# Loop operands of the first two tiles loaded one stage earlier, and the last stores awaited at their use

## What was changed

The buffers of the loop (mtc, kvt, qt, pt) and their semaphores are made ahead of both stages. SyncE of the projection stage issues the loads of tiles 0 and 1, after pair 6 and after a wait for the store of the first inverses (st_m). The last stores of N and P count on semaphores of their own (end_n, end_p), which the end of the projection block doesn't wait for; they are awaited in the loop stage, where last_n is loaded, and ahead of the load of tile 14. The load of last_n moves from the end of the projection block to the start of the loop block. The loop's SyncE loads mtc of tile c just ahead of kvt of tile c, where it was that of tile c + 1, and stores last_m at c == 7, where it was c == 6. To make room, nw and ptw lie in memory that w_up[4] takes later, lane_n and lane_m in that of pjh and pjl.

```diff
+        bridge = ctx.enter_context(ExitStack())
+        DEEP = 2
+        spare = w_up[4][:, E - 3:E, :].rearrange("p e n -> p (e n)").bitcast(f32)
+        nw = [spare[:, u * C:(u + 1) * C].rearrange(...) for u in range(2)]
+        ptw = [spare[:, 2 * (u + 1) * C:2 * (u + 2) * C].rearrange(...) for u in range(2)]
+        mtc, kvt, qt, pt = ...  # as in the loop stage before, DEEP buffers each
+        end_n, end_p = (ctx.enter_context(nc.semaphore(n)) for n in ("end_n", "end_p"))
+        def load_inverse(eng, c):
+            eng.dma_start(mtc[c % DEEP]..., d_mt[c, :, :]).then_inc(ld_m[c % DEEP], 16)
+        # load_kv, load_q, load_p in the same way
...
@@ projection stage, SyncE
                             sp.dma_start(d_n[ds(2 * b + j, 1), :, :]..., nw[j]...)
-                                .then_inc(st_n[j], 16)
+                                .then_inc(st_n[j] if b + 1 < B else end_n, 16)
                             sp.dma_start(d_pt[ds(2 * b + j, 1), :, :]..., ptw[j]...)
-                                .then_inc(st_pt[j], 16)
+                                .then_inc(st_pt[j] if b + 1 < B else end_p, 16)
                     for b in range(B):
                         step(b, b % 2, b // 2, ...)
...
                         if b == 6:
                             sp.wait_ge(s_inv, ONE + 2 * (CH - 1))
                             store_lanes(sp, lane_m, 0, st_m)
-                    for j in range(2):
-                        sp.wait_ge(st_n[j], ONE + 16 * B)
-                    load_lanes(sp, last_n, 1, last_ld)
+                            sp.wait_ge(st_m, ONE + 16 * HS)
+                            for c in range(DEEP):
+                                load_inverse(sp, c)
+                                load_kv(sp, c)
+                                load_q(sp, c)
+                                load_p(sp, c)
                     sp.wait_ge(s_wo, ONE + 16)
                     for u in range(2):
                         sp.wait_ge(st_kv[u], ONE + 16 * (B // 2))
-                        sp.wait_ge(st_pt[u], ONE + 16 * B)
+                        sp.wait_ge(st_pt[u], ONE + 16 * (B - 1))
+                        sp.wait_ge(st_n[u], ONE + 16 * (B - 1))
                         sp.wait_ge(st_q[u], ONE + 16 * (B // 2))
-                    sp.wait_ge(st_m, ONE + 16 * HS)
@@ loop stage, SyncE
-                    inverse_in(0)
-                    for c in range(NC):
-                        v = c % DEEP
-                        if c == 6:
+                    sp.wait_ge(end_n, 32)
+                    load_lanes(sp, last_n, 1, last_ld)
+                    for c in range(DEEP, NC):
+                        if c == 7:
                             sp.wait_ge(last_inv, 2 * (CH - 1))
                             store_lanes(sp, last_m, QT - 1, last_st)
-                        if c + 1 < NC:
-                            inverse_in(c + 1)
+                        if c == NT // 2:
+                            sp.wait_ge(last_st, 16 * HS)
+                        if c == NC - 2:
+                            sp.wait_ge(end_p, 32)
+                        sp.wait_ge(mb_done, c - DEEP + 1)
+                        load_inverse(sp, c)
+                        ...  # then kvt, qt, pt of tile c, with the waits of before
@@ loop stage, VectorE
                     def expert_low(i):
+                        if i == 0:
+                            dve.wait_ge(end_n, 32)
+                            dve.wait_ge(end_p, 32)
```

More of the change, by code:

```diff
@@ L107, in program @@
         ps = ctx.enter_context(nc.psum_tensor("ps", [128, 8, 512], f32))
-        last_n = sb("last_n", [128, CH, LH, CH])
-        last_m = sb("last_m", [128, CH, LH, CH])
-        prod = sb("prod", [128, LH * CH * CH // 4])
+        w_up = [sb(f"w_up{k}", [128, E, HID], f16) for k in range(5)]
+        pjh = sb("pjh", [128, E, HB * C], f16)
+        pjl = sb("pjl", [128, E, HB * C], f16)
+        u32 = mybir.dt.uint32
+        CK, CT, CP = 0, 1, 2
+        take = sb("take", [128, ST], u32)
+        give = sb("give", [128, ST], u32)
@@ new lines, in program @@
+        bpw = sb("bpw", [2, E, C], f16)
+        ones = sb("ones", [128, TP], f16)
+        ident16 = sb("ident16", [128, TP], f16)
+        xb = [sb(f"xb{u}", [66, WIDE], f16) for u in range(2)]
+        g1 = sb("g1", [128, NT])
+        g2 = sb("g2", [128, NT])
+        owner = sb("owner", [1, SL], mybir.dt.int32)
+        count16 = sb("count16", [128, TP], f16)
+        tile16 = sb("tile16", [128, 2 * NT], f16)
+        gth = sb("gth", [HC + 1, 2, E], f16)
+        gtl = sb("gtl", [HC + 1, 2, E], f16)
@@ new lines, in program, with sbb @@
+        gts = sb("gts", [HC + 1, 2, E])
+        bq = sb("bq", [64, E * (HID + C) // 64])
+        bqh = sb("bqh", [64, E * (HID + C) // 64], f16)
+        bql = sb("bql", [64, E * (HID + C) // 64], f16)
+        tri = sb("tri", [128, TP], f16)
+        bridge = ctx.enter_context(ExitStack())
+        def sbb(name, shape, dt=f32):
+            return bridge.enter_context(nc.sbuf_tensor(name, shape, dt))
+        DEEP = 2
+        last_n = sbb("last_n", [128, CH, LH, CH])
+        last_m = sbb("last_m", [128, CH, LH, CH])
@@ new lines, in program @@
+        prod = sbb("prod", [128, LH * CH * CH // 4])
+        spare = w_up[4][:, E - 3:E, :].rearrange("p e n -> p (e n)").bitcast(f32)
+        nw = [spare[:, u * C:(u + 1) * C].rearrange("p (a r i) -> p a r i", a=3, r=4) for u in range(2)]
+        ptw = [spare[:, 2 * (u + 1) * C:2 * (u + 2) * C].rearrange("p (a r i) -> p a r i", a=3, r=4) for u in range(2)]
+        mtc = [sbb(f"mtc{v}", [128, H, CH]) for v in range(DEEP)]
+        kvt = [sbb(f"kvt{v}", [128, H, 2 * D]) for v in range(DEEP)]
@@ L113, in program @@
+        qt = [sbb(f"qt{v}", [128, H, D]) for v in range(DEEP)]
+        pt = [sbb(f"pt{v}", [128, H, 2 * CH]) for v in range(DEEP)]
+        ld_m, ld_kv, ld_q, ld_p = ([ctx.enter_context(nc.semaphore(f"{n}{v}")) for v in range(DEEP)]
+                                   for n in ("ld_m", "ld_kv", "ld_q", "ld_p"))
+        end_n, end_p = (ctx.enter_context(nc.semaphore(n)) for n in ("end_n", "end_p"))
         last_ld = ctx.enter_context(nc.semaphore("last_ld"))
@@ L128, in store_lanes, with load_kv, load_q, load_p @@
                               lanes[LP * g:LP * g + LP, :, :, :].rearrange("p i h j -> p i (h j)")).then_inc(done, 16)
+        def load_inverse(eng, c):
+            eng.dma_start(mtc[c % DEEP][:, :, :].rearrange("p h i -> p (h i)"), d_mt[c, :, :]).then_inc(ld_m[c % DEEP], 16)
+        def load_kv(eng, c):
+            eng.dma_start(kvt[c % DEEP][:, :, :].rearrange("p h d -> p (h d)"), d_kv[c, :, :]).then_inc(ld_kv[c % DEEP], 16)
+        def load_q(eng, c):
+            eng.dma_start(qt[c % DEEP][:, :, :].rearrange("p h d -> p (h d)"), d_q[c, :, :]).then_inc(ld_q[c % DEEP], 16)
+        def load_p(eng, c):
+            eng.dma_start(pt[c % DEEP][:, :, :].rearrange("p h i -> p (h i)"), d_pt[c, :, :]).then_inc(ld_p[c % DEEP], 16)
         def eliminate(eng, math, lane_n, lane_m, m, done, first):
@@ L199, in program @@
             gm = sbm("gm", [128, 3, 4, 2 * CH])
[L200 to L203, removed]
+            lane_n, lane_m = (half[:, :, :].rearrange("p e n -> p (e n)")[:, 0:2 * LH * CH * CH].bitcast(f32)
+                              .rearrange("p (i h j) -> p i h j", i=CH, h=LH) for half in (pjh, pjl))
             t_ready, t_added, tT_filled, tT_out = sem("t_ready"), sem("t_added"), sem("tT_filled"), sem("tT_out")
@@ L266, in step @@
                             sp.dma_start(d_n[ds(2 * b + j, 1), :, :].rearrange("t p c -> (t p) c"),
-                                         nw[j][:, :, :, :].rearrange("p a r i -> p (a r i)")).then_inc(st_n[j], 16)
+                                         nw[j][:, :, :, :].rearrange("p a r i -> p (a r i)")).then_inc(st_n[j] if b + 1 < B else end_n, 16)
                             sp.dma_start(d_pt[ds(2 * b + j, 1), :, :].rearrange("t p c -> (t p) c"),
-                                         ptw[j][:, :, :, :].rearrange("p a r i -> p (a r i)")).then_inc(st_pt[j], 16)
+                                         ptw[j][:, :, :, :].rearrange("p a r i -> p (a r i)")).then_inc(st_pt[j] if b + 1 < B else end_p, 16)
                     store_kvq(0, 0, 0)
@@ L638, in program @@
         held_by[0] = ctx
[L640 to L662, removed]
         st_x = [sem(f"st_x{u}") for u in range(4)]
@@ L683, in of @@
                 return ctx.enter_context(nc.semaphore(name))
[L685 to L689, removed]
             mb = [sbs(f"mb{u}", [128, H, 2, CH]) for u in range(2)]
@@ L704, in program @@
             pjs = [sbs(f"pjs{w}", [128, HB * C]) for w in range(2)]
-            ld_m, ld_kv, ld_q, ld_p = ([of(f"{n}{v}") for v in range(DEEP)] for n in ("ld_m", "ld_kv", "ld_q", "ld_p"))
             fs_ld = [of(f"fs_ld{w}") for w in range(2)]
@@ L725, in _ @@
                     sp.dma_start(bq[:, :], bias).then_inc(s_gt, 16)
-                    def inverse_in(c):
```

(26 more changed lines are left out.)

## The computation

```python
q = l2norm(heads(silu(t @ Wq))); k = l2norm(heads(silu(t @ Wk))); v = heads(silu(t @ Wv))
beta = sigmoid(t @ Wb).transpose(0, 2, 1)
def step(S, inp):                       # 16 chunks, one after the other
    qi, ki, vi, bi = inp
    kk = einsum('bhid,bhjd->bhij', ki, ki)
    T = eye + where(strict, bi[..., :, None] * kk, 0.0)
    rhs = bi[..., None] * (vi - einsum('bhcd,bhde->bhce', ki, S))
    U = solve_triangular(T, rhs, lower=True)
    qk = einsum('bhid,bhjd->bhij', qi, ki)
    O = einsum('bhcd,bhde->bhce', qi, S) + einsum('bhij,bhje->bhie', where(incl, qk, 0.0), U)
    return S + einsum('bhcd,bhce->bhde', ki, U), O
x = x + (t + o @ Wo)
scores = xf @ gate_w.T + gate_b; top_s, top_i = top_k(scores, 2)
for j in range(8):
    out += comb[:, j:j+1] * (gelu(xf @ w_fc[j].T + b_fc[j]) @ w_proj[j].T + b_proj[j])
```

## The kernel as it stood

| what | value |
|---|---|
| time, median of 3 runs | 521.26 us (521.17 to 527.06) |
| the profiled execution: its time, its span | 526.72 us, 525.1 us |
| mean granted TensorE clock | 0.797 of full speed |
| PE, PEld, DVE, ACT, POOL busy | 72%, 59%, 57%, 37%, 47% |
| last matmul of the projection stage | ends about 123.8 us |
| first engine work of the loop stage | 131.94 us |
| TensorE's first product of a loop tile | 138.43 us |

### Its profile

One profiled execution on the slowest core, in us unless ns is written; L12 is line 12 of the kernel. 1 busy time (PEld: TensorE's weight loads), 2 busy tenths in 40 slices (PEclk: granted clock), 3 DMA queues, 4 the chain that ended last, 5 costly groups with the idle time before them and its releaser, 6 DMA issues. The chain is left out here.

```text
span 525.1 us, 20306 instructions
## 1 busy us (share of the span) xinstructions
PE 378.8 (72%) x8195; PEld 311.1 (59%) x8195; DVE 301.1 (57%) x633; ACT 195.9 (37%) x436; POOL 246.7 (47%) x328
## 2 busy tenths in 40 slices
PE   0678988653469778999944412799999999999800
PEld 0345665442247667777723312599988999999700
DVE  2647666683214554777675784346666565656517
ACT  4356565440224354767754401122222222222100
POOL 1431124982499924455615302536666666562210
PEclk9999687675555575999975555599999999999865
DMA  5012237036991185678622100212121112221054
GB/s 196 0 46 96 102 120 198 0 114 178 213 288 53 49 231 148 192 231 258 203 71 64 62 0 10 66 31 62 55 61 56 56 60 54 61 57 38 31 212 163
DMA packets 38785, 54.97 MB, mean 105 GB/s; under 512 B 13190, under 2 KB 33190, under 8 KB 38600
## 3 DMA queue, kind: packets, MB, share of 16 engines
q1 hardware_dynamic: 30826, 29.42, 18.3%
q0 software_dynamic: 7616, 23.21, 15.3%
q10 hardware_dynamic: 288, 1.57, 0.7%
HBM read 35.47 MB, written 18.71 MB: 103 GB/s over the span
## 5 line engine op out<-in xcount | busy, mean ns | idle before, releaser
L1553 POOL DMA_INDIRECT d_y<-yo,give x46 | 50.7, 1102 | 66.4 <-DVE yo L1524 59.3
L1437 PE MATMUL ps<-xs,w_up 128*128 128x256 f16 x552 | 79.5, 277 | 0.3 <-issue 0.3
L1540 POOL DMA_INDIRECT row<-d_x,take x46 | 47.1, 1024 | 42.1 <-POOLq L1183 28.4
L1437 PEld LDWEIGHTS ps<-xs,w_up 128*128 x552 | 54.4, 99 | 8.0 <-issue 0.6
L1481 ACT ACTIVATE xb<-xs 64x256 f16<-64x256 f16 x23 | 9.6, 417 | 114.2 <-DVE xs L1505 114.2
L1517 DVE TENSOR_TENSOR hl<-hw,hh 128x512 f16<-128x512 f32 x69 | 48.9, 709 | 2.4
L771 POOL TENSOR_SCALAR kx<-kvt,cst 128x192 f32<-128x192 f32 x32 | 29.9, 945 | 39.2 <-DMA kvt<-d_kv 35.3
L1456 PE MATMUL ps<-pjh,hh 128*128 x276 | 46.3, 250 | 0.8 <-DVE hl L1517 0.7
L1524 DVE COPY yo<-ps 128x384 f32<-128x384 f32 x23 | 12.8, 558 | 58.8 <-PE ps L1456 58.8
L1456 PE MATMUL ps<-pjh,hl 128*128 x276 | 46.1, 249 | 0.0
L1456 PE MATMUL ps<-pjl,hh 128*128 x276 | 46.0, 249 | 0.0
(11 more groups left out here) (221 smaller groups left out, 954.1 us busy)
## 6 DMA issues: line engine op xcount, KB each, us to landing
pjs<-wproj POOLq DMA_DIRECT2D x8, 576.0 KB, 7.3
d_kv<-kvw SPq DMA_DIRECT2D x8, 384.0 KB, 2.5
d_pt<-ptw SPq DMA_DIRECT2D x16, 192.0 KB, 2.4
kvt<-d_kv SPq DMA_DIRECT2D x16, 192.0 KB, 3.2
pt<-d_pt SPq DMA_DIRECT2D x16, 192.0 KB, 3.1
x_sb<-wfc POOLq DMA_DIRECT2D x8, 384.0 KB, 5.5
fcs<-wfc POOLq DMA_DIRECT2D x8, 384.0 KB, 5.7
d_q<-qw SPq DMA_DIRECT2D x8, 192.0 KB
```

The source lines that it names most:

```text
L1437: last = nc.tensor.matmul(ps[:, NP * u + m // 2, (m % 2) * WIDE:(m % 2 + 1) * WIDE], w[k][:, m * 128:(m + 1) * 128], x, start=(k == 0), st ...
L1540: nc.gpsimd.indirect_dma_start(row[s % RB][:, half, :], None, d_x.rearrange("p t c -> (p t) c"), bass.IndirectOffsetOnAxis(ap=take[:, at:a ...
L1553: nc.gpsimd.indirect_dma_start(d_y, bass.IndirectOffsetOnAxis(ap=give[:, at:at + 1], axis=0), yo[s % YB][:, half, :], None).then_inc(s_ysc ...
```

## Timing with the edit

New time over old: 1.0133, so slower.

| kernel | median | runs | range |
|---|---|---|---|
| before | 523.66 us | 10 | 521.17 to 529.00 us |
| changed | 531.10 us | 10 | 526.28 to 532.83 us |

The changed kernel takes 1.0133 times the time of the kernel before (95% interval 1.009 to 1.0175): some 7 us slower, where 1.4 us faster was forecast. The ratios and intervals in this text are estimated from the single runs of two kernels and not from their two medians, so a quotient of medians differs a little from them (here 1.0142). One execution of either kernel can lie several us off its median. They are compared piece by piece.

What follows compares the result with a forecast made beforehand. At the border of the stages it took SyncE's list of transfers, then a wait for data, as the bound, not arithmetic. Adding 3.0 us and removing 4.4 us gave -1.4 us, or 519.9 us, range 516.8 to 523.4 us.

Steps and rivals of the forecast that it cites:

- an inverse comes one tile later: In the loop's list of loads: the changed order of later loads, held to be hidden by work on TensorE.
- all moved stalls: In the loop, from the changed order of later loads: may add or take one or two microseconds.
- The border's sum: Between projection stage and loop: 3.0 us added, 4.4 us removed, net -1.4 us.
- the longer list of SyncE: End of the projection block: store wait, eight loads and four stores run to 133.8 us against 130.84 us, 3.0 us later.
- the wait for data that goes: Loop start: without the wait for kvt, the first product needs about 1.9 us in place of 6.3 us, gaining 4.4 us.
- The first inverses' store: In SyncE's projection list: issued at 122.18 us, lands after some 5.3 us, so SyncE goes on near 128.1 us.
- nearly whole: The loop is a serial chain of tiles, so a shift of its start reaches the kernel's end almost undiminished.
- strongest way to the other side: First inverses' store landing after 8.1 us (2.8 us) plus late mtc of tile 7 (about 1 us): 523.7 us; no chance given.
- mtc of tile 7 comes late behind the second store: In the loop at tile 7: the second store of inverses delays that load, about 1 us more.
- The absolute forecast: Whole kernel: 519.9 us, range 516.8 to 523.4 us, with chance 0.94 of staying within 2%.

## Looking back

### Why the prediction was wrong

**The main cause.** The changed kernel took 531.10 us against 523.66 us because the loop's SyncE loads the inverse (mtc) of a tile one tile later than before. VectorE works in order and scales that inverse ahead of writing the new state, so a late inverse holds up the serial chain of tiles. This part alone, put into the kernel before, took 535.22 us against 524.55 us (2.0% slower). With the loop's list of loads and its second store put back as they were, and all the rest of the change kept, the kernel took 525.89 us against 524.55 us (ratio 1.0018, interval 0.9991 to 1.0046). The last seven tiles take 48.6 to 49.8 us in the three profiled kernels with the late inverse and 41.7 to 43.2 us in the four with the early one, the kernel before among these.

**The step that failed.** The prediction named this part ("an inverse comes one tile later") and held it "to be hidden by work on TensorE". It worked out no slack for that load and allowed one or two microseconds for all moved stalls. That a later load stays hidden holds for most of the first tiles, which last 9 to 12 us: in the kernel before, 6 to 8 us lie there between the place of the list to which the load moves and VectorE's use of the inverse. From tile 8 on the kernel before alternates between tiles of 5.0 and 7.1 us at a full clock, and the same distance has shrunk to 4.4 us (224.37 to 228.81 us). A transfer of mtc takes 2.1 to 7.1 us there (median 3.1 us), and 2.2 to 6.5 us (median 3.9 us) in the changed kernel. The slow end of these ranges doesn't fit. All of it could have been read from the kernel before alone, in a late tile.

**What made it dear.** The waits of VectorE from tile 5 on in the changed kernel add up to 6.5 us (2.50, 1.99 and 2.05 us). Behind the wait of 1.99 us the tile was 2.1 us longer and the next one 2.6 us more, as the granted clock fell to 0.52 of full speed; the windows of 215 to 270 us have 0.84 where the kernel before has 0.97. The Trainium skill, page "TensorE: Matmul & The Clock Gate", section "HAM oscillation — how this bites in real kernels", describes matmuls that run at the lower clock behind a wait for data. This trace shows the same order of events, but behind a shorter wait than those of the page's example: TensorE's was 1.41 us. It isn't so after each one. In the kernel before with the late inverse alone, TensorE's wait of 0.86 us in tile 9 was followed by a tile of 5.01 us at 1.00 and its wait of 1.83 us in tile 11 by one of 7.66 us at 0.50; with only the store moved back in the changed kernel, a wait of 0.95 us in tile 9 was followed by 7.59 us at 0.55. And behind VectorE's wait of 2.05 us in tile 13 the last full tile took 6.42 us against 6.25 us, as the clock is low there in both kernels (0.66 and 0.73). That the waits bring the clock down is argued from this order, not tested by itself.

**The border's sum was right.** At the border of the two stages the prediction added 3.0 us for the longer list of SyncE in the projection stage and took off 4.4 us for the wait for data that goes. The first inverses' store was forecast to hold SyncE for 5.9 us and held it 6.3 us. The start of the loop's block came 3.3 us later after the projection, and the time from there to the first product shrank by 4.6 us (6.49 to 1.93 us). Net 1.2 us against the forecast 1.4 us.

**That it reaches the end "nearly whole" was wrong.** The prediction took it that an earlier start of the chain of tiles is an earlier end. With the loads' order put back, the time should have fallen by the border's 1.2 to 1.4 us, and the interval ends at 0.5 us faster. One place where it is given back is seen in the traces: from the update of tile 1 to that of tile 2 the two kernels with the old border take 10.54 and 10.47 us, three with the new border (the changed one, and those with its list of loads or only its second store put back) 12.12, 11.57 and 12.13 us. In that stretch TensorE stands without a releaser for 1.24 and 1.17 us with the old border and 2.27 to 2.82 us with the new one. These waits look like waits for code. They stand in the middle of one product's 96 matmuls, 15 of them before and 81 behind, where TensorE needs no new data. The profile's queue of instructions moves 39 packets in 0.64 MB, 16.4 KB each:

```profile
q8 instruction: 39, 0.64, 0.5%
```

Between this wait and the one before it lie 125 matmuls and 125 weight loads (80 + 3 + 3 + 24 + 15), in each of these five traces. The Trainium skill, page "Runtime: NRT & Kernel Launch", section "Instruction fetch mechanics", says that an engine's code is refilled over a DMA queue of its own in blocks of 16 KiB or 256 instructions; the 250 instructions and the 16.4 KB agree. It calls the cost of crossing a block mostly hidden; if these waits are such crossings, it isn't hidden here. In one run with the second expert's weights moved two tiles later this wait vanished and another, of 4.01 us, came behind the weights in their new place. So what these waits are isn't settled. That the new border makes the wait longer because the weights are issued sooner after the first tile's start is argued, not shown.

**The rivals.** The forecast's strongest way to the other side was that the first inverses' store lands after 8.1 us and that mtc of tile 7 comes late behind the second store; it gave 523.7 us. The first store landed in 6.3 us. The late mtc of tile 7 was there (2.50 us of VectorE, 1.91 us of TensorE), but it was not a net loss: the kernel before waits 4.73 us for kvt of tile 6 behind the same store, which the change avoids, and from the update of tile 4 to that of tile 8 the changed kernel takes 31.41 us where the kernel before takes 33.42 us. With the store moved back alone, the wait for mtc came one tile earlier and was 6.23 us, and the time was 531.20 us against 524.55 us. The new places of the buffers don't cost: GpSimd's last step of 128x234 elements in the first inversion takes 0.81 us in both kernels, and with the buffers in their new places and the list as before no loss was measured. The absolute forecast also stood on too low a start: it went from 521.26 us, the median of three runs, where ten runs of the kernel before have 523.66 us. That is 2.4 of the 11.2 us by which 519.9 us missed.

**What stays open.** The late inverse alone cost 2.0% and the whole change 1.3%, though the rest of it gained nothing that can be measured. The store's place at tile 7 explains about 2 us of this in the traces: it is in neither of the two runs that take the change apart, and from the update of tile 4 to that of tile 6 the kernels take 16.25 us with it and 19.9 to 21.0 us without it. But the run that moved it back alone gave the same time as the changed kernel (ratios 1.0144 and 1.0133), within intervals of half a per cent to either side, and the early inverse with the store at tile 7 was not run. The trace of the late inverse alone also shows only 6.4 us of the 10.7 us between the medians. So the difference isn't assigned.

### What to carry to other kernels

In an in-order list of loads, one position earlier or later is a whole tile of lead. Work out the slack of each load in the fastest tiles of the loop, and hold it against the longest landing time seen there, not the median. A load whose consumer stands ahead of the serial chain's step in an in-order engine is part of that chain, however small it is, and a short wait of TensorE can be paid once more in its clock. When a border is rewritten to gain a microsecond, keep the order inside the loop as it was, and measure the two apart.

### What the runs showed of the hardware

A wait of 1.41 us of TensorE was followed by a tile at 0.52 of the full clock, 2.6 us longer than its like, where the tile before the wait had run at 1.00. A wait of 0.95 us was followed by such a tile too (0.55), and one of 0.86 us was not (1.00).

Two waits of TensorE without a releaser stand 125 matmuls and 125 weight loads apart in five traces, the second in the middle of one product; it is 1.2 us long in two of them and 2.3 to 2.8 us in three.

One load of 2 x 384 KB took 6.1 us (the median of its two transfers) when it was issued ahead of ten transfers of weights by GpSimd, and 18.2 us when it was issued 2.8 us behind the first of them. The Trainium skill, page "DMA: Bandwidth & Descriptors", section "Issuing engines are not separate DMA queues", says that transfers of all issuing engines run on the same 16 DMA engines and interleave; the trace agrees, and shows how unevenly the time can come out.
